# The low half of the normalised, scaled tile is made on VectorE instead of GpSimd

**Trace summary.** The page is one execution under the profiler, slowest core; times in us unless marked ns, Lnnn a source line. Parts: engine busy times, 40 slices in busy tenths (PEclk is TensorE's granted clock), DMA queues, the critical chain, the costliest instruction groups (busy, mean ns, idle before and its releaser), DMA issues. The chain is left out here.

```text
span 545.4 us, 10466 instructions
## 1 busy us (share of the span) xinstructions
PE 486.6 (89%) x3416; PEld 444.2 (81%) x3416; DVE 467.0 (86%) x1138; ACT 415.1 (76%) x771; POOL 444.2 (81%) x752
## 2 busy tenths in 40 slices
PE   3387698999999999999999999999999999889974
PEld 3276686898998899898989899889989899779954
DVE  4989987989889988989899988989898988998725
ACT  2548667788787978788887888787987878897642
POOL 0158999798899979997999889997989889978863
PEclk9758999999999999999999999999999999999988
DMA  6931220111013101310014100310103001200102
GB/s 226 385 123 65 78 78 19 61 40 39 22 40 118 38 20 40 128 46 23 20 39 137 30 31 22 135 40 20 41 36 121 1 20 40 98 2 19 40 22 77
DMA packets 16904, 35.18 MB, mean 64 GB/s; under 512 B 2000, under 2 KB 2128, under 8 KB 16848
## 3 DMA queue, kind: packets, MB, share of 16 engines
q1 hardware_dynamic: 16848, 34.48, 18.4%
HBM read 26.08 MB, written 8.39 MB: 63 GB/s over the span
## 5 line engine op out<-in xcount | busy, mean ns | idle before, releaser
L732 PE MATMUL bank_att<-h_hi,pt_hi 128*128 128x256 f32 x512 | 148.9, 291 | 9.8 <-DVE pt_lo L674 9.8
L732 PE MATMUL bank_att<-h_lo,pt_hi 128*128 128x256 f32 x512 | 145.5, 284 | 0.0
L732 PE MATMUL bank_att<-h_hi,pt_lo 128*128 128x256 f32 x512 | 145.4, 284 | 0.0
L732 PEld LDWEIGHTS bank_att<-h_hi,pt_hi 128*128 128x128 f32 x512 | 98.0, 191 | 20.4 <-issue 15.7
L732 PEld LDWEIGHTS bank_att<-h_lo,pt_hi 128*128 128x128 f32 x512 | 98.1, 192 | 0.1
L732 PEld LDWEIGHTS bank_att<-h_hi,pt_lo 128*128 128x128 f32 x512 | 98.0, 191 | 0.0
L760 PE MATMUL bank_acc<-adjT_hi,x1s_hi 128*128 128x512 f32 x256 | 78.8, 423 | 9.7 <-DVE gt_lo L558 6.0
L591 DVE SCALAR_TENSOR_TENSOR score<-score 128x1024 f32<-128x1024 f32 x64 | 85.5, 1336 | 1.8 <-ACT score L499 1.3
L674 DVE TENSOR_TENSOR pt_lo<-bank_pt,pt_hi 128x512 fp32r<-128x512 f32 x128 | 82.0, 680 | 1.3 <-ACT pt_hi L484 0.6
L847 PE MATMUL bank_pt<-ident,prob 128*128 128x128 f32 x512 | 68.6, 278 | 14.8 <-DVE prob L582 10.5
L474 ACT ACTIVATE elu<-bank_att,per_row 128x256 f32<-128x256 f32 x64 | 30.4, 475 | 67.0 <-PE bank_att L732 57.3
(11 more groups left out here) (118 smaller groups left out, 1186.3 us busy)
## 6 DMA issues: line engine op xcount, KB each, us to landing
xT_sb<-xT_d SPq DMA_DIRECT2D x32, 256.0 KB, 2.7
x<-x_d SPq DMA_DIRECT2D x32, 256.0 KB, 3.6
out_d<-x SPq DMA_DIRECT2D x32, 256.0 KB, 2.0
adj_sb<-adj_d SPq DMA_DIRECT2D x8, 512.0 KB, 8.0
x<-adjT_d SPq DMA_DIRECT2D x8, 512.0 KB, 3.6
s2b<-W_d SPq DMA_DIRECT2D x1, 256.0 KB, 2.9
s2b<-a_d SPq DMA_DIRECT2D x1, 256.0 KB, 5.0
score<-W_d SPq DMA_DIRECT2D x1, 256.0 KB, 6.1
```

The costliest lines, as they stand in the source:

```text
L732: mm = pe.matmul(bank, lhs[l](p), rhs[r](p), start=first and j == 0, stop=last and j == len(passes) - 1, skip_group_check=skip)
```

**Old kernel.**

| | before |
|---|---|
| median of three runs | 548.68 us |
| profiled execution, its own time | 547.5 us |
| profiled execution, span | 545.4 us |
| TensorE (PE) busy | 486.6 us, 89% |
| VectorE (DVE) busy | 467.0 us, 86% |
| GpSimd (POOL) busy | 444.2 us, 81% |
| ScalarE (ACT) busy | 415.1 us, 76% |

**Task.**

```python
# x: (8, 1024, 256), adj: (1024, 1024) of zeros and ones, all float32
h   = x @ W
e   = leaky_relu(h @ a1 [:, None] + h @ a2 [None, :], 0.2) * adj
x1  = layernorm(x + elu(softmax(e) @ h + beta * h))
dis = where(deg > 0, rsqrt(deg), 0)            # deg = adj.sum(axis=1)
out = layernorm(x1 + (adj * dis[:, None] * dis[None, :]) @ (x1 @ weight) + bias)
```

**Patch.** The two GpSimd operations and their waits go. VectorE makes the same values in one instruction, (x1 * dis) - x1s_hi, placed ahead of `leaky_of` in its step. ScalarE's exponential no longer waits for `x1s_split` before it writes `elu`.

```diff
@@ gpsimd, step @@
-                if live(b, t, -2):
-                    k, s = (t - 2) % T, slot(u, t, -2)
-                    wait(pool, x1s_used, n - 3)
-                    if isinstance(b, int) and n in (2, 6):
-                        pool.wait_ge(dis_ready, n // 4 + 1)
-                    pool.wait_ge(x1_ready, n - 1)
-                    if live(b, t, -1):
-                        pool.wait_ge(r_done, n)
-                    pool.tensor_tensor(elu[:, :], x1[:, s, :], dis[:, k:k + 1].to_broadcast([P, D]),
-                                       ALU.mult).then_inc(x1s_done, 1)
-                    pool.wait_ge(x1s_rounded, n - 1)
-                    pool.wait_ge(x1s_done, n - 1)
-                    pool.tensor_tensor(x1s_lo[:, t % 2, :], elu[:, :], x1s_hi[:, t % 2, :].bitcast(F32),
-                                       ALU.subtract).then_inc(x1s_split, 1)
@@ scalar, step @@
                     wait(act, r_done, n)
-                    if live(b, t, -2):
-                        act.wait_ge(x1s_split, n - 1)
                     nc.scalar.activation(elu[:, :], bank_att[:, 0:D], ACT.Exp,
@@ vector @@
+            def rest_of_x1s(b, u, t):
+
+                n = b * T + t
+                k = (t - 2) % T
+                if n in (2, 6):
+                    dve.wait_ge(dis_ready, n // 4 + 1)
+                dve.wait_ge(x1s_rounded, n - 1)
+                dve.scalar_tensor_tensor(out=x1s_lo[:, t % 2, :], in0=x1[:, slot(u, t, -2), :], scalar=dis[:, k:k + 1],
+                                         in1=x1s_hi[:, t % 2, :].bitcast(F32), op0=ALU.mult,
+                                         op1=ALU.subtract).then_inc(x1s_split, 1)
@@ vector, step @@
                 if live(b, t, -1) and t < 4:
                     dve.wait_ge(stats_done, n)
+                if live(b, t, -2):
+                    rest_of_x1s(b, u, t)
                 if live(b, t, 2):
                     leaky_of(b, t)
```

More of the change, by code:

```diff
@@ L160, in build @@
         last_result_ready = sem("last_result_ready")
-        x1s_done = sem("x1s_done")
         x1s_rounded, x1s_split, x1s_used = sem("x1s_rounded"), sem("x1s_split"), sem("x1s_used")
```

**Predicted.** TensorE, busy 193.93 of 200 us, was taken to bound the gain to about 15 us of idle time. With 3 to 4 us steady and 1 us at start and end, 548.7 - 4.5 = about 544 us, range 535 to 554.

**Outcome.** The kernel now needs 0.86% more time.

The changed kernel takes 552.86 us (median of four runs, 551.91 to 554.13) against 548.31 us before (546.88 to 549.32 in the same comparison): a ratio of 1.0086, 95% interval 1.0055 to 1.0118. It is slower by about 4.6 us. The profiled execution took 551.91 us, its span is 550.1 us (545.4 before).

What follows compares the result with a forecast made beforehand.

Steps and rivals of the forecast that it cites:

- The new instruction costs 0.47 us, GpSimd loses 1.77 us a tile.: Per tile: GpSimd sheds 1.77 us, 113.2 us in all; VectorE gains 64 instructions of 0.47 us, about 30 us.
- Less GpSimd work ahead of the residual should take most of VectorE's waits for it away.: VectorE before its statistics: most waits for the residual, 0.85 us in the step shown, go; 0.38 us better per such step.
- One wait is swapped for another: Steps like the one shown: the new instruction, awaiting ScalarE's rounded half, ends at 302.39 us; leaky ReLU started at 302.35 anyway.
- A quarter of TensorE's 15 us of idle time, 3 to 4 us, is won in the steady part.: Steady stretch: TensorE idles 3.0%, about 15 us over some 490 us; a quarter of that, 3 to 4 us, is gained.
- The two engines slow each other where both read SBUF.: GpSimd's product beside the leaky ReLU: 1.62 us against 0.94 us on average; without it VectorE gets a little back.
- Another 1 us at the start and the end.: Start and end of the kernel, where GpSimd is in the path: a further gain of 1 us.
- VectorE is in the loop in every step and a third of 30 us shows, 558 us: Every step: VectorE, busy 179.10 of 200 us, shows a third of its added 30 us; slower by over 0.3% given 0.26.

**Why the prediction was wrong.**

The prediction was 544 us, faster by 4.5 us; the kernel takes 552.9 us and is 4.6 us slower.

**The main cause.** In steps 6 and 7 of a batch GpSimd's power (the inverse root) for the second layer norm and VectorE's masked maximum over a tile's scores start within a tenth of a microsecond of each other. Before, VectorE waited for the elu between the leaky ReLU and the maximum, so that the maximum started 0.72 us behind the leaky ReLU's end, and in the step 6 that was read the power started 0.14 us ahead of it and took 0.71 us. The new instruction takes 0.40 us ahead of the leaky ReLU and used up that wait: the maximum now starts 0.50 us behind the leaky ReLU's end and 0.08 us ahead of the power, which takes 1.71 us, and the residual behind it, for which VectorE waits, comes later. Steps 6 and 7 grew by 1.44 of the 1.61 us that a steady batch grew. Of this 0.57 and 0.52 us lie between the leaky ReLU and the residual, where the power now comes late, and the rest ahead of the leaky ReLU, where the new instruction stands. With 0.2 us of useless work added to VectorE in front of the maximum in the 14 steps 6 and 7, the changed kernel took 544.8 us instead of 552.9 and the power 0.70 us again; a delay of 0.34 us in front of the leaky ReLU alone, with GpSimd's two operations kept, made the kernel before slower, 556.4 us against 548.0, with the power at 1.71 us.

**"The new instruction costs 0.47 us, GpSimd loses 1.77 us a tile."** Right in size: it is 0.48 us long, the next one starts 0.40 us behind its start, and GpSimd's busy time fell from 444.2 to 361.5 us.

**"Less GpSimd work ahead of the residual should take most of VectorE's waits for it away."** This is the step that failed. VectorE's statistics waited for the residual for 27.3 us in 33 tiles before and for 31.2 us in 47 tiles after. The row from which 0.85 us was read was of a step 1, and there the wait shrank, but only to 0.57 us; in all steps 0, 1, 4 and 5 together the waits fell from 24.9 to 19.5 us, by about a fifth and not by most. In steps 6 and 7, which had next to no such wait before, 1.7 us in all, they grew to 10.9 us, 0.77 us in nearly every one. The two operations taken away lay behind the residual of one tile and ahead of the first norm of the next; the residual is set by the chain behind that norm's statistics, in steps 4 to 7 eight small GpSimd operations and a negated maximum, and in steps 6 and 7 that chain now ends later, because of the power.

**"One wait is swapped for another" in the early steps.** Right: the new instruction waits for ScalarE's rounded half there (0.17 us at the end of a step 1), and steps 0 and 1 gained only 0.18 us each.

**"A quarter of TensorE's 15 us of idle time, 3 to 4 us, is won in the steady part."** Instead TensorE was busy for 189.81 of 200 us, less than the 193.93 before, and the six batches behind the first eight tiles cost 10.0 us more. Nor was the gain there with the power in first again: with the 0.2 us of added work a steady batch took 60.8 us against 60.4 before, and what that kernel gained it gained at the start and the end. An idle share bounds a gain, it does not say which way the time goes.

**"The two engines slow each other where both read SBUF."** The mechanism was right, but it was counted only as a small gain for VectorE, and never followed to the small GpSimd operations that remained. The gain was there: the mean of the leaky ReLU fell from 1336 to 1217 ns, 7.6 us in 64 tiles. The loss is the power, 0.71 us before and 1.71 us after. The Trainium skill (SBUF — State Buffer, "Who interferes with whom") says that a VectorE instruction with two SBUF inputs contends with a GpSimd instruction that reads SBUF, and that "Issue order, not op shape, decides who blocks." The trace agrees for the power that starts second: it ends 0.57 us behind the maximum's end.

**"Another 1 us at the start and the end."** Too small: 1.15 us came up to the first statistics (loads are in that stretch, and it varies from kernel to kernel), 3.38 us from there to the eighth tile's, 1.35 us at the end. In the first batch GpSimd also splits the transposed adjacency, 2.4 us a tile, so its relief counts there. With GpSimd relieved and VectorE's new instruction cut to 2 of 256 columns, the kernel took 540.6 us against 546.6.

**The rival, "VectorE is in the loop in every step and a third of 30 us shows, 558 us".** Right in sign, wrong in mechanism (and its sum, 548.7 + 10, is 558.7). VectorE's idle time did stay the same, 6.0 us a batch. But with VectorE simply the limit, the added 0.2 us of work could not have made the kernel 8 us faster; there VectorE's idle time fell to 4.5 us a batch.

What stays open: the remaining steps of a batch, 0.1 to 0.2 us longer in steps 2 to 5 and 0.18 us shorter in 0 and 1, were not tested by an experiment. In steps 4 and 5 the trace shows a cost and a gain side by side: the leaky ReLU starts 0.39 to 0.40 us later behind the statistics, and the residual comes 0.26 us sooner behind the leaky ReLU.

**What to carry to other kernels.**

Before moving work between VectorE and GpSimd, list the pairs of their instructions that start close together and both read SBUF, with the distance between the starts: a delay of a few tenths of a microsecond on one engine can turn the order round, and then a 0.7 us operation takes 1.7 us in every such step. Count the net loss to what waits behind it, here 0.57 us in a step 6, since another small operation did the waiting before. A wait that "costs nothing" can be what lets the other engine in. The sign of such a loss is a small instruction whose duration has two values, with the long one ending a fixed time (here 0.57 us) behind a large instruction of the other engine; read durations per step, since the mean of the group (1.08 us for this power) hides it.

**What the runs showed of the hardware that was not expected.**

- The order is decided within about 0.1 us. The power took 0.70 or 0.71 us where its recorded start was 0.10 us or more ahead of the masked maximum's (0.10, 0.13 and 0.14 us in a step 6 of three kernels), and 1.71 to 1.79 us where it was 0.01 us ahead, or 0.04, 0.07 or 0.08 us behind (a step 6 of four others). The Trainium skill (Perfetto Trace Analysis, "GPSIMD Engine Instruction") warns that recorded GpSimd spans are unreliable and should be read from start to start; by that measure too the power took 0.78 us before (337.05 to 337.83) and 1.78 us after.
- The power that starts first does not hold the maximum up: before, the maximum began at 337.19 us, inside the power's 337.05 to 337.76 us, and took the usual 1.22 us. The GpSimd operation behind the power then waited, 0.63 us against 0.20 us. The Trainium skill (SBUF — State Buffer, "Who interferes with whom") says, for VectorE's 2-port modes, that whoever issues first gets the shared pair of ports for the whole instruction; for this maximum and a GpSimd operation of 128x2 elements the trace does not show that.
